# A decoder in one launch: the two 64-feature attentions with values of 64 features per head

## The edit

The value weights are only transposed (`value_weights`), so values keep 64 features per head. The product of values and probabilities (`context`) comes out with features on partitions and head pairs in eight blocks; ScalarE copies it to SBUF, and `output` then multiplies it with the output weights, eight products that accumulate. All users of a tile follow a new order, one for "a1" (`rope_slot`) and one for "x3" (`plain_slot`); queries and keys come in single units between the other stages, and the values have PSUM banks 4 and 5, which the scores use too. A wait can be put before the last product of a unit (`before_last`).

```diff
-            def value_output(name):
+            def value_weights(name):
                 for c in range(8):
-                    for hh in range(2):
-                        f = slice(64 * hh, 64 * hh + 64)
-                        mm = pe.matmul(PS[:, 4 + 2 * hh + c // 4, (c % 4) * P:(c % 4 + 1) * P],
-                                       W[name + "_wvT"][f, c * P:(c + 1) * P], W[name + "_wo"][f, c * P:(c + 1) * P], ...)
+                    mm = pe.transpose(PS[:, 4 + c // 4, (c % 4) * P:(c % 4 + 1) * P], W[name + "_wvT"][:, c * P:(c + 1) * P], ident)
...
+                def values(t):
+                    pe.wait_ge(s["b_vsrc"], n + 1)
+                    pe.wait_ge(s["b_masked"], n + 1)
                     for a in range(2):
-                        for j in range(2):
-                            for hh in range(2):
-                                mm = pe.matmul(PS[64 * hh:64 * hh + 64, 2 * a + j, :], vsrc[:, a, 0],
-                                               wvo[:, hh, 512 * j:512 * j + 512], start=True, stop=True)
+                        for hh in range(2):
+                            mm = pe.matmul(PS[64 * hh:64 * hh + 64, 4 + a, :], vsrc[:, a, 0],
+                                           wv64[:, hh].rearrange("p c d -> p (c d)"), start=True, stop=True)
...
+                def context(t):
+                    for c in range(8):
+                        for a in range(2):
+                            for hh in range(2):
+                                f = slice(64 * hh, 64 * hh + 64)
+                                at = (c % 4) * P + 64 * a
+                                mm = pe.matmul(PS[f, 6 + c // 4, at:at + 64], v64[f, a, c], PT[f, c, 64 * a:64 * a + 64],
+                                               start=True, stop=True)
                 def output(t):
-                    pe.wait_ge(s["b_copied"], n + 1)
-                    pe.wait_ge(s["b_v_staged"], 2 * n + 2)
+                    pe.wait_ge(s["b_context_staged"], base + t + 1)
                     for c in range(8):
-                        for a in range(2):
-                            mm = pe.matmul(PS[64 * a:64 * a + 64, 6, 0:P], PT[:, c, 64 * a:64 * a + 64], v64[:, a, c],
-                                           start=(c == 0), stop=(c == 7))
+                        mm = pe.matmul(PS[:, 6, 0:P], context64[:, c], W[name + "_wo"][:, c * P:(c + 1) * P],
+                                       start=(c == 0), stop=(c == 7))
...
# TensorE, a tile (u = unit of tile t+2). before: turn, scores(t+1), output, u0 u1 u2 u3, values(t+1)
+                def rope_slot(t, p, first, after):   # turn, u0, scores(t+1), u1, context, values(t+1), u2, output, u3
+                def plain_slot(t, p, first, after):  # u0, scores(t+1), u1, turn, u2, context, values(t+1), u3, output
...
# VectorE. before: take(t+1), tile_norm(t-1), add(t), u0 u1, denominators(t+1), u2 u3
+                def rope_slot(t, p, first, after):   # tile_norm(t-1), u0, take(t+1), u1, denominators(t+1), add(t), u2 u3
+                def plain_slot(t, p, first, after):  # denominators(t), take(t+1), tile_norm(t-1), add(t)
...
# ScalarE. before: turned(t), u0 u1, exps(t+1), u2 u3, values(t+1)   (units in "x3" alone)
+                def rope_slot(t, p, first, after):   # turned(t), context(t), exps(t+1), values(t+1)
+                def plain_slot(t, p, first, after):  # u0 u1, turned(t), u2, context(t), values(t+1), u3, exps(t+1)
...
# GpSimd. before: rstd(t-1), u0 u1, source(t+1), normalise(t+1), u2 u3   (units in "a1" alone)
+                def rope_slot(t, p, first, after):   # u0, source(t+1), u1, normalise(t+1), rstd(t), u2 u3
+                def plain_slot(t, p, first, after):  # source(t+1), normalise(t), rstd(t)
```

More of the change, by code:

```diff
@@ L195, in decoder_program @@
         r64 = hatm[:].rearrange("p a b c -> p (a b c)")[:, 0:2048].rearrange("p (r i c t) -> p r i c t", r=2, i=2, c=4)
-        v64 = place["v64"].rearrange("p (a c n) -> p a c n", a=2, c=8)
+        v64 = place["v64"][:, 0:1024].rearrange("p (a c d) -> p a c d", a=2, c=8)
+        context64 = place["v64"][:, 1024:2048].rearrange("p (c q) -> p c q", c=8)
         zlines = (arena[:, q64_at:q64_at + NQ * S // 2].bitcast(BF16), probs[:, 0:NQ * S // 2].bitcast(BF16))
@@ L764, in attention64 @@
                 w = {k: W[name + "_" + k] for k in (("wq", "wqs", "wk", "wks") if rope else ("wq", "wk"))}
[L766 to L795, removed]
@@ L797, in values, with unit @@
-                def values(t, behind_keys=True):
+                def unit(t, r, before_last=lambda: None):
+                    if not (isinstance(t, int) and t == 0):
+                        pe.wait_ge(s["b_qk_read" if rope else "x3_staged"], 4 * t + (r - (1 if rope else 3)))
+                    elif rope and r >= 2:
+                        pe.wait_ge(s["b_qk_read"], r - 1)
+                    src = HT3 if r < 2 else ksrc
+                    for i in range(2 if rope else 1):
+                        weight = w[("wq", "wk")[r // 2] + "s" * i]
+                        for c in range(4):
+                            f = 4 * (r % 2) + c
+                            if c == 3 and i == (1 if rope else 0):
+                                before_last()
+                            mm = pe.matmul(PS[:, (2 * (r % 2) + i) if rope else r, c * P:(c + 1) * P],
+                                           weight[:, f * P:(f + 1) * P], src[:, t, :], start=True, stop=True)
+                    mm.then_inc(s["b_unit_ready"], 1)
@@ L812, in values @@
                         mm.then_inc(s["b_v_ready"], 1)
                 def score_waits(t, first=False):
[L815 to L819, removed]
+                    pe.wait_ge(s["b_staged" if rope else "x3_staged"], 4 * t + 4)
                     if not first:
-                        pe.wait_ge(s["b_masked"], n)
+                        pe.wait_ge(s["b_v_staged"], 2 * (base + t))
@@ L831, in scores, with turn @@
                     mm.then_inc(s["b_scores"], 1)
-                def turn(t, first, after):
+                def turn(t, first):
                     n = base + t
@@ L841, in turn @@
                             pe.wait_ge(s["b_probs"], 2 * n + 2)
-                        if c == 7 and after:
-                            score_waits(t + 1)
                         mm = pe.transpose(PS[:, 6 + c // 4, (c % 4) * P:(c % 4 + 1) * P],
@@ L847, in turn, with context_waits @@
                             mm.then_inc(s["b_turned"], 1)
-                def output(t):
-                    n = base + t
-                    pe.wait_ge(s["b_copied"], n + 1)
-                    pe.wait_ge(s["b_v_staged"], 2 * n + 2)
+                def context_waits(t):
+                    pe.wait_ge(s["b_copied"], base + t + 1)
+                    pe.wait_ge(s["b_v_staged"], 2 * (base + t) + 2)
+                def context(t):
                     for c in range(8):
                         for a in range(2):
-                            mm = pe.matmul(PS[64 * a:64 * a + 64, 6, 0:P], PT[:, c, 64 * a:64 * a + 64], v64[:, a, c],
-                                           start=(c == 0), stop=(c == 7))
-                    mm.then_inc(s["b_y"], 1)
@@ L860, in slot @@
-                def slot(t, p, first, after):
-                    turn(t, first, after)
+                            for hh in range(2):
[3 more added lines that the diff above has]
+                                               start=True, stop=True)
+                        if c % 4 == 3:
+                            mm.then_inc(s["b_context"], 1)
@@ new lines, in output @@
+                def output(t):
+                    pe.wait_ge(s["b_context_staged"], base + t + 1)
+                    for c in range(8):
+                        mm = pe.matmul(PS[:, 6, 0:P], context64[:, c], W[name + "_wo"][:, c * P:(c + 1) * P],
+                                       start=(c == 0), stop=(c == 7))
+                    mm.then_inc(s["b_y"], 1)
+                def rope_slot(t, p, first, after):
+                    turn(t, first)
+                    if after == 2:
+                        unit(t + 2, 0, lambda: score_waits(t + 1))
+                    elif after:
+                        score_waits(t + 1)
@@ L862, in slot @@
                     if after:
                         scores(t + 1)
+                    if after == 2:
+                        unit(t + 2, 1, lambda: context_waits(t))
+                    else:
+                        context_waits(t)
+                    context(t)
+                    if after:
+                        values(t + 1)
+                    if after == 2:
+                        unit(t + 2, 2)
                     output(t)
                     if after == 2:
-                        queries_keys(t + 2)
@@ L867, in slot @@
-                    if after:
-                        values(t + 1, after == 2)
+                        unit(t + 2, 3)
+                def plain_slot(t, p, first, after):
+                    if after == 2:
```

(194 more changed lines are left out.)

22 lines of the change are left out of this document (7 added, 15 removed).

## What the kernel has to compute

```python
# L1_attn: q = x Wq, k, v = x Wkv, rope on q and k, causal softmax, (p v) Wo
# L3_xattn:
attention = einsum('HIi,BTI,Bti->BHTt', einsum('HIO,HiO->HIi', w_q, w_k), x_query, x_key)
attention = softmax(where(mask, attention / math.sqrt(kq_dim), -1e+30))
w_vo = einsum('HIO,HOi->HIi', w_v, w_o)
output = einsum('BHTt,BHtI->BTI', attention, einsum('HIi,BtI->BHti', w_vo, x_value))
```

## The kernel as it stood

| | |
|---|---|
| time, median of 3 (lowest to highest) | 1029.22 us (1028.97 to 1031.26) |
| profiled execution: its time, its span | 1030.01 us, 1028.2 us |
| TensorE (PE) busy | 720.5 us, 70% |
| VectorE (DVE) busy | 575.4 us, 56% |
| ScalarE (ACT) busy | 326.2 us, 32% |
| GpSimd (POOL) busy | 289.9 us, 28% |
| mean granted TensorE clock | 0.831 of full speed |

### Profiler output for the unedited kernel

One profiled execution on the slowest core, in us unless ns is written; L12 is line 12 of the kernel. 1 busy time (PEld: TensorE's weight loads), 2 busy tenths in 40 slices (PEclk: granted clock), 3 DMA queues, 4 the chain that ended last, 5 costly groups with the idle time before them and its releaser, 6 DMA issues.

```text
span 1028.2 us, 20094 instructions
## 1 busy us (share of the span) xinstructions
PE 720.5 (70%) x7748; PEld 511.3 (50%) x7763; DVE 575.4 (56%) x1250; ACT 326.2 (32%) x602; POOL 289.9 (28%) x372
## 2 busy tenths in 40 slices
PE   2776499978959999766897666666392589983050
PEld 2553144445657768445565454455292366652040
DVE  6775777745547667478345575685112555556321
ACT  1111366532211322354232553553130155540010
POOL 2222011104544463301145354001303102220605
PEclk9987699989989999988798775685586799996585
DMA  9100000001100000000040000000152400005152
GB/s 365 70 1 1 8 7 7 3 2 39 37 2 2 2 1 0 2 1 1 10 180 13 1 1 1 1 1 1 47 176 57 181 2 2 1 1 204 59 147 59
DMA packets 28662, 43.53 MB, mean 42 GB/s; under 512 B 6720, under 2 KB 20288, under 8 KB 28080
## 3 DMA queue, kind: packets, MB, share of 16 engines
q1 hardware_dynamic: 21904, 36.06, 10.2%
q0 software_dynamic: 1808, 4.07, 1.3%
q10 hardware_dynamic: 4880, 2.43, 0.8%
HBM read 34.52 MB, written 7.60 MB: 41 GB/s over the span
## 4 chain that ended last, share of the span: by engine, by line
issue 54%; POOL 14%; PE 11%; POOLq 8%; DVE 7%; DMA 3%; ACT 1%; DVEq 1%; SPq 0%; ACTq 0%
POOLq L1412 4%; POOL ln_rstd L1413 3%; PE PS L793 3%; POOLq L1547 3%; POOL X L1546 2%; PE PS L944 2%; DMA hatm<-slots 2%; POOL hatm L1556 2%; PE PS L952 1%; POOL probs L1518 1%; POOL arena L1513 1%; DVE probs L1618 1%; POOL slots L1551 1%; POOL mx L1454 1%; POOL probs L1459 1%
## 5 line engine op out<-in xcount | busy, mean ns | idle before, releaser
L793 PE MATMUL PS<-HT,arena 128*128 128x128 f32 (+1 forms) x640 | 81.1, 287 | 6.4 <-DVE hatm L1618 4.7
L793 PEld LDWEIGHTS PS<-HT,arena 128*128 128x128 f32 x640 | 76.8, 200 | 10.7 <-DVE hatm L1618 6.0
L893 PE MATMUL PS<-HT,wx 128*128 128x512 f32 x160 | 81.0, 633 | 1.5 <-ACT HT L1082 1.5
L1411 POOL TENSOR_TENSOR ln_var<-ln_mv,eps_col 128x1 f32<-128x1 f32 (+1 forms) x66 | 16.5, 250 | 230.0 <-DVE ln_mv L1625 207.3
L1546 POOL TENSOR_TENSOR X<-X,arena 128x512 f32<-128x512 f32 x40 | 50.6, 1267 | 81.8 <-DVE arena L1618 81.6
L372 PE MATMUL PS<-pack_const,H 128*128 128x128 f32 x96 | 22.1, 387 | 63.2 <-DVE H L1630 49.7
L1618 DVE TENSOR_TENSOR arena<-arena,PS 128x512 f32<-128x512 f32 x40 | 27.5, 687 | 61.8 <-ACT arena L1304 61.8
L810 PE MATMUL PS<-hat,vsrc 128*64 128x512 f32 x256 | 59.4, 599 | 1.9 <-ACT arena L1269 1.7
L1513 POOL TENSOR_TENSOR arena<-hatm 128x512 f32<-128x512 f32 x32 | 40.1, 1272 | 65.4 <-DVE hatm L1618 65.4
L1518 POOL TENSOR_TENSOR probs<-probs,rden 128x512 f32<-128x512 f32 x32 | 32.7, 1043 | 89.6 <-DVE rden L2042 89.5
L901 PEld LDWEIGHTS PS<-wx,arena 128*128 128x128 f32 x320 | 42.8, 197 | 25.9 <-issue 15.5
(11 more groups left out here) (390 smaller groups left out, 1684.3 us busy)
## 6 DMA issues: line engine op xcount, KB each, us to landing
arena<-in_w SPq DMA_DIRECT2D x16, 512.0 KB, 4.9
arena<-in_w SPq DMA_DIRECT2D x8, 1024.0 KB, 11.1
wx<-in_moe SPq DMA_DIRECT2D x20, 192.0 KB, 2.4
arena<-in_attn SPq DMA_DIRECT2D x1, 3072.0 KB, 21.4
slots<-hat SPq DMA_DIRECT2D x1, 2048.0 KB, 14.8
arena<-in_attn SPq DMA_DIRECT2D x1, 2048.0 KB, 7.8
hatm<-slots SPq DMA_DIRECT2D x8, 256.0 KB, 3.1
outs<-hatm ACTq DMA_DIRECT2D x8, 256.0 KB, 2.8
```

The costliest lines, as they stand in the source:

```text
L793: mm = pe.matmul(PS[:, (2 * (r % 2) + i) if rope else r, c * P:(c + 1) * P], weight[:, f * P:(f + 1) * P], src[:, t, :], start=True, stop= ...
L893: mm = pe.matmul(bank(2 * h + i), wx[:, p, i], HT[:, 512 * h:512 * h + 512], start=True, stop=True)
```

## Timing with the edit

The kernel now needs 2.0% more time.

The changed kernel takes 1050.61 us (median of 4 executions, 1043.10 to 1058.68) against 1029.43 us before: a ratio of 1.0197, 95% interval 1.015 to 1.0244. Two repeats on other occasions gave 1.0131 (1.0083 to 1.0180) and 1.0225 (1.0176 to 1.0275). It is slower, by more than was predicted. The four executions lie in two pairs, 1043.10 and 1043.89 us, and 1057.32 and 1058.68 us, and the median stands between them. The profiled execution took 1057.32 us, with a span of 1055.4 us.

The account below looks back on a forecast made before the run. TensorE was taken to bound both attentions, with almost nothing gained there and waiting added: 8 + 2 + 3 - 2 - 1 = 10 us slower. Predicted 1039 us, range 1030 to 1047; chances 0.13 faster, 0.07 the same, 0.80 slower.

Parts of the forecast that it names:

- TensorE's work: Both attentions, each tile: values halve, output is replaced, context is added; sum -0.8 to +0.1 us a tile, likely -0.1.
- The wait in the middle tiles of "x3": x3: next tile's sums wait behind the residual add; about 1.2 us on each of 7 tiles, some 8 us.
- The ends of "x3": x3, last two tiles: forecast to cost little more or less than before the change.
- The last two tiles cost little more or less than before: x3, last two tiles: no sizeable loss added to the some 8 us of the 7 other tiles.
- "a1": a1: middle waits hidden; tile 6 scores +2 us, tile 7 context and copy +3 us, shorter first values give back 1.8 us.
- - 1: Whole kernel: last term of the sum 8 + 2 + 3 - 2 - 1 = 10 us, given without explanation.
- that the arithmetic costs this much in any order: Rival in the nearly-old-order experiment: kernel as slow as the changed one, 1043 us or more; no chance given.
- that only the new order costs: Theory in the nearly-old-order experiment: arithmetic only +0.2 us a tile, x3 about 113 us, kernel about 1036 us; no chance given.

## Looking back

### Why the prediction was right on the direction and wrong on the size

It was forecast that the kernel gets slower by about 10 us, 8 of them in "x3"; it got slower by 21 us (1029.43 to 1050.61 us, medians), outside the range of 1030 to 1047 us. Two profiles of the changed kernel are used here, of executions of 1045.06 and 1057.32 us. The main cause of the outcome is the new place of the softmax sums in "x3": they stand on VectorE behind the residual add of the tile before, and that add waits for the last stage of TensorE's list. With the sums, the exponentials and the division moved ahead of that add, and all else as changed, the median of the kernel was 1032.14 us against 1031.01 us of the kernel before, and the "x3" stage, between 126.0 and 127.5 us in the changed kernel, took 110.7 us (108.8 before the change).

TensorE's work. It was forecast that values get cheaper by 1.8 us a tile and that context and output take that back, for -0.8 to +0.1 us. Measured: values 1.94, context 2.08, output 1.95 us, 5.97 in place of 5.64, so +0.3 us. Right in kind, and 0.2 us outside its bounds, because the context took more than the 1.2 to 2.0 us estimated and the values more than 1.83 us. The context takes 2.08 us for 64 instructions while the scores take 1.16 us for as many of the same shape. Its inputs on partitions 0 to 63 go to output partitions 0 to 63 and those on 64 to 127 to 64 to 127, where the scores use all four pairings; so it uses two of four quarters of the array, as the forecast said. No run changed the placement alone. The Trainium skill, page "TensorEngine Tiling (Array Packing)", section "Tile-to-Partition Mapping", gives four tiles in the 64 by 64 mode, each tied to one half of the inputs and one half of the outputs; the trace agrees, with 2.08 us for two pairings and 1.16 us for four.

The wait in the middle tiles of "x3". Forecast: about 1.2 us a tile. Measured from the transposes of tile 0 to those of tile 6: 80.6 us against 71.8 us before, 8.8 us for six tiles, 1.5 us each. Right in kind, and a little low. With the sums early the same stretch is 71.8 us.

The ends of "x3". "The last two tiles cost little more or less than before" is the step that failed. From the transposes of tile 6 to the end the changed kernel needs 23.25 us and the kernel before 17.74 us. The forecast gave no row for this term and left out that the clock can fall there: in these tiles TensorE has no queries and keys of later tiles to compute, and it waits 2.7 and 3.6 us for the probabilities. Behind these waits TensorE ran at 1.2 GHz: the context took 3.68 us, not 2.08. With the idle time filled by products that nobody reads, the same stretch took 18.85 us, so the half clock costs 4.4 us here, and 1.1 us are left for all else. With the sums early the stretch is 17.7 us, so this loss too hangs on their place. The kernel before ran at half clock in its last tile too (granted 0.53); the change did so in two tiles, and with a stage more in each. The first tile was missed as well (22.1 us from the stage's start to its transposes, against 19.2). Of these 2.9 us, 0.7 are gone before its scores begin, in the first queries and keys; in the rest, ScalarE now copies the values first and loads the table for the exponential after them. Before the change, ScalarE's and VectorE's lines were:

```profile
831.48 1.28 ACT L1274 ACT_TABLE_LOAD   x1
...
832.81 1.23 DVE L1618 TENSOR_TENSOR probs<-probs,mx 128x1024 f32<-128x1024 f32 x1
...
834.07 1.06 ACT L1274 ACTIVATE probs<-probs 128x1024 f32<-128x1024 f32 x1 [1.31 <-DVE probs L1618]
```

The load hid behind VectorE, and the exponential followed at once. In the changed kernel it starts 2.4 us after VectorE is done (844.12 to 846.52):

```profile
842.89 1.23 DVE L1671 TENSOR_TENSOR probs<-probs,mx 128x1024 f32<-128x1024 f32 x1
...
844.61 0.60 ACT L1277 ACTIVATE arena<-PS 128x512 f32<-128x512 f32 x1 [0.26 <-PE PS L787]
...
845.22 1.28 ACT L1289 ACT_TABLE_LOAD   x1
846.52 1.06 ACT L1289 ACTIVATE probs<-probs 128x1024 f32<-128x1024 f32 x1
```

Together: 8.8 in the middle, 5.5 at the last two tiles, 2.9 at the first are the 17.2 us of the profile at 1045.06 us. That copies and load cause 2.2 of the 2.9 is read from the rows; no run tried it.

"a1". Forecast: 2 us at tile 6, 3 us at tile 7, 1.8 us back at the start. Measured in that profile: 2.9 us more from the transposes of tile 6 to those of tile 7, 1.1 us more behind these, 1.8 us less ahead of those of tile 0, 0.7 us in between, 3.0 us in all. The sum is right and the mechanisms are (the scores of tile 7 wait 2.3 us for GpSimd behind the transposes of tile 6), but 2.9 and 1.1 us are not the 2 and 3 us forecast: the two errors cancel, which is luck. In the profile at 1057.32 us the last tile's context and output also ran at half clock (3.68 and 3.78 us in place of 2.08 and 2.05), and "a1" lost 5.3 us.

The forecast's sum ends in "- 1", and it names no row for that. In the profile at 1045.06 us the stages other than "a1", "x3", x0 and f0 took 5.1 us less than before, and no run shows why; with 17.2 us more in "x3" and 3.0 us more in "a1" that gives its 15.0 us.

What the forecast had no term for: the stages x0 and f0, whose work the change leaves almost as it was, cost 6.4 us more in the profile at 1057.32 us than in the one at 1045.06 us, at a granted clock of 0.88 and 0.86 in place of 0.91 and 0.91. Executions of one and the same changed kernel lay between 1043 and 1059 us, so the fastest are within the range that was given. The median of 1050.61 us isn't, but it stands between two executions at 1043 to 1044 us and two at 1057 to 1059 us; on two further occasions the medians of the changed kernel were 1046.08 and 1049.46 us. How far the forecast missed is so in part chance. The kernel before spreads too, 1027 to 1037 us in 26 executions, the five longest at mean granted clocks of 0.813 to 0.819; none of these was profiled.

Rivals that fell: that the arithmetic costs this much in any order (with it and the sums early, "x3" is 1.9 us from the kernel before), and that only the new order costs (the arithmetic in nearly the old order took 1051.47 us, and "a1" 152.89 us in place of 140.48; by its rows the values stage of 1.94 us covers less of the rotary work than 3.65 us did, and TensorE waited 8.3 us for GpSimd there). The new order with the old arithmetic wasn't run.

### What to carry to other kernels

Where TensorE is full, cutting a stage and adding another of the same size gains nothing, but it shifts what covers what: list for each wait which stages stand between the cause and its user, before and after. An operation that closes a tile (here the residual add) must not stand in a queue ahead of one that the next tile's first stage needs. When a wait of some microseconds opens on TensorE, price what follows at half clock (1.2 GHz) too, from rows that show it, and look at the first and last tiles by themselves, where nothing fills the gap.

### What the runs showed of the hardware

Filling waits with useless products made "x3" 4.4 us shorter than in the profile at 1045.06 us (125.96 to 121.55 us), all of it behind the transposes of tile 6, and brought the context in its last tiles from 3.68 to 2.08 us. Half clock doesn't follow every wait of this size: behind the wait of 2.34 us ahead of the first transposes of "x3" the first four took 0.66 us in the profile at 1045.06 us, while in the one at 1057.32 us all eight ran on end in 2.12 us, as they do at half clock in the last tiles. Nor does filling pay by itself: with the sums early and the last tile of "a1" filled, "a1" was 1.3 us shorter than with the sums early alone (143.44 to 142.10 us), and yet the kernel took 1037.88 us against 1028.76 us of the kernel before on that occasion, where the sums early alone had been level with it.

VectorE's mask addition, with both operands in SBUF, takes 1.22 us before the change, and in the changed kernel 1.82 to 2.04 us whenever GpSimd divides at the same time. At 878.09 us it started while GpSimd's division ran until 878.83 us, and it ended at 879.91 us, 1.08 us after that. The operation before it, with one operand in PSUM, took its usual 1.23 us beside the same division. The Trainium skill, page "SBUF — State Buffer", section "SBUF: two separate sides", says that a VectorE operation with two SBUF inputs and a GpSimd operation that reads SBUF take a port pair as an exclusive lock, so that the later one waits for the whole of the earlier; the trace agrees, to the 0.14 us by which the 1.08 us fall short of 1.22. Here it cost nothing that the end saw, since ScalarE came to the exponentials only 3.7 us after VectorE was done (872.54 against 868.84 us).
